# Moving a first chunk load, half of a sine table and a late chunk split in a paged-attention kernel

**Profiler page.** The page is one execution under the profiler, slowest core; times in us unless marked ns, Lnnn a source line. Parts: engine busy times, 40 slices in busy tenths (PEclk is TensorE's granted clock), DMA queues, the critical chain, the costliest instruction groups (busy, mean ns, idle before and its releaser), DMA issues.

```text
span 2385.1 us, 59477 instructions
## 1 busy us (share of the span) xinstructions
PE 2294.8 (96%) x15361; PEld 2067.9 (87%) x15361; DVE 1743.4 (73%) x5982; ACT 1287.4 (54%) x2984; POOL 1102.3 (46%) x1335
## 2 busy tenths in 40 slices
PE   4799999999999999999999999999999999999996
PEld 3789999998989999999898999999898999999981
DVE  7677777777777777777777777777777777777767
ACT  4455555555555555555555555555555555555545
POOL 2445445445445444544544544544645544544450
PEclk7899999999999999999999999999999999999999
DMA  8777777778877777777877777777878767777753
GB/s 271 222 205 227 215 221 215 210 214 239 237 236 219 214 214 215 221 220 227 239 234 215 220 209 215 222 221 214 237 241 231 213 203 209 204 204 203 205 161 128
DMA packets 723842, 516.80 MB, mean 217 GB/s; under 512 B 82400, under 2 KB 648816, under 8 KB 723696
## 3 DMA queue, kind: packets, MB, share of 16 engines
q1 hardware_dynamic: 538176, 310.38, 44.9%
q0 software_dynamic: 37408, 134.78, 18.7%
q10 hardware_dynamic: 148112, 70.06, 10.5%
HBM read 475.59 MB, written 39.32 MB: 216 GB/s over the span
## 4 chain that ended last, share of the span: by engine, by line
PE 85%; DVE 5%; SPq 4%; issue 2%; ACT 2%; ACTq 1%; DMA 1%; POOL 0%; DVEq 0%; POOLq 0%
PE pF L1256 33%; PE pO L1348 18%; PE pS L1256 15%; PE pPT L1329 9%; PE pO L1349 4%; PE pQ L1301 3%; SPq L357 2%; PE pPN L1330 2%; DVE PB L978 1%; ACT PB L759 1%; ACTq L357 1%; DVE QU L1023 1%; SPq L353 0%; DVE QU L1012 0%; SPq L369 0%
## 5 line engine op out<-in xcount | busy, mean ns | idle before, releaser
L759 ACT ACTIVATE PB<-PB,BIAS 128x544 f32<-128x544 f32 x512 | 384.1, 750 | 646.1 <-DVE BIAS L978 645.6
L978 DVE CUSTOM_DVE_ANT_0 PB<-pS,MASK 128x544 f32<-128x544 f32 x512 | 369.8, 722 | 304.3 <-PE pS L1256 300.1
L1348 PEld LDWEIGHTS pO<-PTS,VV 128*128 128x128 f32 x4096 | 526.3, 192 | 75.1 <-DVE OTL L966 44.1
L1348 PE MATMUL pO<-PTS,VV 128*128 128x128 f32 x4096 | 547.1, 277 | 31.0 <-DVE OTL L966 30.3
L618 POOL DMA_INDIRECT VV<-in_vc,IDXC x256 | 263.6, 1030 | 568.1 <-PE pO L1349 356.4
L1256 PE MATMUL pS<-KK,QTH 128*128 128x288 f32 (+1 forms) x2048 | 458.3, 313 | 3.3 <-DMA KK<-kd 1.6
L639 POOL TENSOR_TENSOR RSTD<-RV,EXPO 128x4 f32<-128x4 f32 (+1 forms) x192 | 181.2, 944 | 449.4 <-DVE RV L1016 449.4
L1256 PE MATMUL pF<-WH,XH 128*128 128x512 f32 x768 | 315.5, 411 | 22.0 <-DVE WL L966 12.6
L1329 PE MATMUL pPT<-IDENT,PB 128*128 128x128 f32 x2048 | 333.7, 286 | 2.3 <-DVE PB L993 2.3
L651 POOL TENSOR_TENSOR QU<-QU,TAB 128x512 f32<-128x512 f32 (+1 forms) x192 | 266.2, 1387 | 136.1 <-DVE QU L1023 136.0
L1256 PEld LDWEIGHTS pS<-KK,QTH 128*128 128x128 f32 x2048 | 323.5, 192 | 4.3 <-issue 4.0
(11 more groups left out here) (110 smaller groups left out, 4003.8 us busy)
## 6 DMA issues: line engine op xcount, KB each, us to landing
KK<-kd SPq DMA_DIRECT2D x3080, 64.0 KB
KK<-kd ACTq DMA_DIRECT2D x1016, 64.0 KB
accd<-ACC SPq DMA_DIRECT2D x64, 256.0 KB, 3.4
XR<-in_xT SPq DMA_DIRECT2D x63, 256.0 KB, 3.3
kd<-KOUT SPq DMA_DIRECT2D x25, 512.0 KB, 3.3
ACC<-accd SPq DMA_DIRECT2D x48, 256.0 KB
STAGE<-in_wqkv SPq DMA_DIRECT2D x13, 512.0 KB
KIN<-in_kT SPq DMA_DIRECT2D x25, 256.0 KB, 4.4
```

The lines of the kernel that those rows point to most:

```text
L759: nc.scalar.activation(PB[:, u % 2, :], PB[:, u % 2, :], ACT.Exp, bias=BIAS[:, u:u + 1], scale=-1.0, accum_out=RSUM[:, u:u + 1]).then_inc( ...
L978: nc.vector.tensor_tensor_reduce(out=PB[:, u % 2, :], in0=pSC, in1=MASK[:, u // 2 % 2, :], scale=SCALE, scalar=3e38, op0=ALU.add, op1=ALU.min,
L1348: mm(pO[:, 0:P], VV[:, b, k, hk * D:(hk + 1) * D], PTS[:, u % 2, k, :], start=(k == 0), stop=False)
```

**Old kernel.**

| | before |
|---|---|
| median of 3 runs | 2389.66 us (2388.34 to 2392.62) |
| profiled execution, its own time | 2386.95 us |
| its span in the trace | 2385.1 us |
| TensorE busy, share of the span | 2294.8 us, 96% |
| VectorE, ScalarE, GpSimd busy | 73%, 54%, 46% |
| mean granted TensorE clock, share of full speed | 0.988 |

**Computes.**

```python
# x: (64, 32, 512); 32 query heads, 8 key heads, head size 128; 16 pages of 32 keys per batch
q, k, v = x @ Wq.T, x @ Wk.T, x @ Wv.T
q, k = rope(rmsnorm(q, q_norm_w), pos), rope(rmsnorm(k, k_norm_w), pos)   # pos = cache_seqlens + arange(32)
k_all = concat([k_cache[block_table], k]); v_all = concat([v_cache[block_table], v])
probs = softmax(where(valid, q @ k_all.T / sqrt(128), -1e30))
x = x + (probs @ v_all) @ Wo.T
x = x + (gelu(x_masked @ W_sess[session] + b_sess[session]) @ W2 + b2) * time_mask
```

**Change tried.** Tile 0's chunk (KIN) is asked for in the set-up, behind the first half of the sine table. The second half of the angles is computed on VectorE in slots 0 to 3 of tile 0, in the buffer STAGE that later holds Wo, and its sines on ScalarE in slot 4; its store, the session loads and the first load of Wo follow in tile 0 on the sync queue. ScalarE evicts the first two projections ahead of the first sines, and GpSimd loads values after the rotations. In tile 14 the chunk is split in slots 2 and 3 rather than 4 and 5, and ScalarE copies transposed queries ahead of weight units.

```diff
+ANGLES_AT = {0: range(0, 3), 1: range(3, 5), 2: range(5, 7), 3: range(7, 9)}
@@ sync, set-up
-            trig_out(0)
-            sp.wait_ge(v_xl, 1)
-            load_x(sp, 1)
             sp.wait_ge(v_place, NP)
             sp.wait_ge(d_kd, CHUNKS * 16)
             load_k(sp, 0, 0, 0, 0, NPP // 2)
+            sp.wait_ge(v_xl, 1)
+            load_x(sp, 1)
             load_k(sp, 0, 0, 1, 0, NPP)
-            trig_out(1)
+            trig_out(0)
+            sp.dma_start(KIN[:, :], kT[AHEAD]).then_inc(d_kin[AHEAD], 16)
+            load_k(sp, 0, 0, 2, 0, NPP)
             for i in range(2):
-                sp.wait_ge(d_tabs[i], 32)
+                sp.wait_ge(d_tabs[i], 16)
             sp.wait_ge(g_rope, 3)
             load_tab(1)
             sp.sem_inc(s_step, 1)
-            load_k(sp, 0, 0, 2, 0, NPP)
-            sp.wait_ge(v_wl, 5)
-            load_wo(0, 0)
...
@@ sync, tile
-                if c is not None and par == 0:
+                if c is not None and par == 0 and known(T) != 0:
...
                     store_k(sp, c, KOUT[:, :, :, :, :])
                 if known(t) == 0:
                     load_wo_kin(p, 2)
+                if known(T) == 0:
+                    trig_out(1)
...
+                    for i in range(2):
+                        sp.wait_ge(d_tabs[i], 32)
+                    sp.sem_inc(s_step, 1)
+                    load_wo(0, 0)
                 if ahead or nxt:
                     keys(p1, T + 1, t1, 2)
@@ gpsimd, set-up
-            pool.wait_ge(v_kl, CHUNKS)
-            load_v(0, 0, 0)
             rsqrt(0, 0)
...
             rope(0, 2)
+            pool.wait_ge(v_kl, CHUNKS)
+            pool.wait_ge(d_kd, CHUNKS * 16)
+            load_v(0, 0, 0)
             load_v(0, 0, 1)
@@ scalar, set-up
+            for j in range(2):
+                projected(0, j, 0, start=True)
             act.wait_ge(v_kl, CHUNKS)
             trig(0)
-            for j in range(3):
-                projected(0, j, 0, start=True)
+            projected(0, 2, 0, start=True)
...
-            act.wait_ge(v_angle, 2)
-            trig(NT // 2)
+            xh(1)
             qth(0, 2, 0)
-            xh(1)
@@ scalar, tile
+                    if first and u == 4:
+                        act.wait_ge(v_angle, 2)
+                        trig(1)
...
-                    if u == 4 and par == 0 and c is not None:
+                    if u == (2 if ahead == 1 else 4) and par == 0 and c is not None:
                         kh(c)
...
+                    if ahead or nxt:
+                        for j in thirds("turn", u):
+                            qth(T + 1, j, 1 - par)
                     if ahead <= 1 and nxt:
                         for k in HIGH[ahead][u]:
                             wh(p + 1, k)
-                    if ahead or nxt:
-                        for j in thirds("turn", u):
-                            qth(T + 1, j, 1 - par)
@@ vector, set-up
-            angles(NT // 2, NT // 2)
-            dve.wait_ge(a_sin, 6)
+            dve.wait_ge(a_sin, 4)
             link(nc.vector.memset(PN[:, :, :], 0.0))
+            xl(1)
             qtl(0, 2, 0)
-            xl(1)
@@ vector, tile
                     norm(T, u)
+                    if first and u in ANGLES_AT:
+                        angles(1, ANGLES_AT[u])
...
-                    if u == 5 and par == 0 and c is not None:
+                    if u == (3 if ahead == 1 else 5) and par == 0 and c is not None:
                         kl(c)
```

More of the change, by code:

```diff
@@ L118, in cond_resid_kernel @@
         IDXW = sb("IDXW", [P, NT], U32)
-        ANG = PTS[:, :, :, :].rearrange("p i k n -> p (i k n)")
-        TURNS = PN[:, :, :].rearrange("p u k -> p (u k)")
-        TRIG = VV[:, 2:4, :, :].rearrange("p b k c -> p b (k c)")
+        ANG = PTS[:, :, :, :].rearrange("p i k n -> p (i k n)")[:, 0:NT // 2 * HALF]
+        TURNS = PN[:, :, :].rearrange("p u k -> p (u k)")[:, 0:NT // 2 * HALF]
+        TRIG = VV[:, 2:4, :, :].rearrange("p b k c -> p b (k c)")[:, :, 0:NT // 2 * HALF]
         KIN0 = VV[:, :, :, :].rearrange("p b (a k) c -> p (b a) (k c)", k=2)
@@ L452, in _, with trig_out @@
             load_k(sp, 0, 0, 0, 0, NPP // 2)
+            sp.wait_ge(v_xl, 1)
+            load_x(sp, 1)
             load_k(sp, 0, 0, 1, 0, NPP)
-            trig_out(1)
+            def trig_out(n):
+                h = NT // 2
+                for i in range(2):
+                    sp.wait_ge(a_sin, 3 + 2 * n + i)
+                    src = TRIG[:, i, :] if n == 0 else STAGE[:, i, :]
+                    sp.dma_start(tabd[n * h:(n + 1) * h, :, 1 - i, :].rearrange("t p f -> p t f"),
+                                 src.rearrange("p (t f) -> p t f", f=HALF)).then_inc(d_tabs[i], 16)
+            trig_out(0)
+            sp.dma_start(KIN[:, :], kT[AHEAD]).then_inc(d_kin[AHEAD], 16)
+            load_k(sp, 0, 0, 2, 0, NPP)
             for i in range(2):
-                sp.wait_ge(d_tabs[i], 32)
+                sp.wait_ge(d_tabs[i], 16)
             sp.wait_ge(g_rope, 3)
@@ L461, in _ @@
             sp.sem_inc(s_step, 1)
-            load_k(sp, 0, 0, 2, 0, NPP)
-            sp.wait_ge(v_wl, 5)
-            load_wo(0, 0)
-            sp.dma_start(SESS[:, :], sess_b, allow_slow_non_contiguous=True).then_inc(e_sess, 16)
-            for b in range(BT):
-                sp.dma_start(SESSC[b * S:(b + 1) * S, :], sess_c[b, :].partition_broadcast(S)).then_inc(e_sess, 16)
             def keys(p, T, t, b, lo=0, hi=NPP):
@@ L564, in tile @@
                     load_wo_kin(p, 2)
+                if known(T) == 0:
+                    trig_out(1)
+                    sp.dma_start(SESS[:, :], sess_b, allow_slow_non_contiguous=True).then_inc(e_sess, 16)
+                    for b in range(BT):
+                        sp.dma_start(SESSC[b * S:(b + 1) * S, :], sess_c[b, :].partition_broadcast(S)).then_inc(e_sess, 16)
+                    for i in range(2):
+                        sp.wait_ge(d_tabs[i], 32)
+                    sp.sem_inc(s_step, 1)
+                    load_wo(0, 0)
                 if ahead or nxt:
@@ L613, in load_v @@
                 if b >= 2 and known(T) == 0:
-                    pool.wait_ge(d_tabs[b - 2], 32)
+                    pool.wait_ge(d_tabs[b - 2], 16)
                 pool.sem_inc(g_step, 1)
@@ L678, in _ @@
             rope(0, 2)
+            pool.wait_ge(v_kl, CHUNKS)
+            pool.wait_ge(d_kd, CHUNKS * 16)
+            load_v(0, 0, 0)
             load_v(0, 0, 1)
-            pool.wait_ge(d_kd, CHUNKS * 16)
             for b in range(2):
@@ L829, in _, with trig @@
                 first_wh(k)
[L831 to L836, removed]
+            def trig(n):
+                a, r = (ANG, TURNS) if n == 0 else (STAGE[:, 0, :], STAGE[:, 1, :])
+                sin, cos = (TRIG[:, 0, :], TRIG[:, 1, :]) if n == 0 else (a, r)
+                nc.scalar.activation(sin, a, ACT.Sin).then_inc(a_sin, 1)
+                nc.scalar.activation(cos, r, ACT.Sin, bias=HALF_PI[:, 0:1], scale=-1.0).then_inc(a_sin, 1)
             act.wait_ge(v_angle, 1)
@@ L1066, in first_kl, with angles @@
                 minus(kout(k)[:, :, :, 1, :], by_page(KIN0[:, k, :]), kout(k)[:, :, :, 0, :]).then_inc(v_kl, 1)
[L1068 to L1082, removed]
+            def angles(n, steps=range(9)):
+                a, r = (ANG, TURNS) if n == 0 else (STAGE[:, 0, :], STAGE[:, 1, :])
+                h = NT // 2
+                for i in steps:
+                    if i == 0:
+                        link(nc.vector.tensor_tensor(a.rearrange("p (t f) -> p t f", t=h),
+                                                     LENP[:, n * h:(n + 1) * h].unsqueeze(2).to_broadcast([P, h, HALF]),
+                                                     FREQ.unsqueeze(1).to_broadcast([P, h, HALF]), ALU.mult))
+                    elif i == 1:
+                        link(nc.vector.tensor_scalar(r, a, 1.0 / (2 * math.pi), None, ALU.mult))
+                    elif i in (2, 3):
+                        link(nc.vector.tensor_scalar(r, r, ROUND if i == 2 else -ROUND, None, ALU.add))
+                    elif i < 7:
+                        link(nc.vector.scalar_tensor_tensor(out=a, in0=r, scalar=-TURN_PARTS[i - 4], in1=a, op0=ALU.mult, op1=ALU.add))
+                    elif i == 7:
+                        link(nc.vector.tensor_scalar(a, a, PI_DOWN, -PI_DOWN, ALU.min, ALU.max))
+                    else:
+                        link(nc.vector.scalar_tensor_tensor(out=r, in0=a, scalar=-1.0, in1=a, op0=ALU.mult, op1=ALU.max))
+                        dve.sem_inc(v_angle, 1)
@@ L1093, in _ @@
             link(nc.vector.tensor_scalar(LENP, LENI, TOK[:, 0:1], None, ALU.add))
-            angles(0, NT // 2)
+            angles(0)
             dve.wait_ge(d_page, 16)
```

**Estimate beforehand.** TensorE, busy almost without a break from tile 2, was taken as the bound. 14.5 us won less costs gave net 11, plus 3 at pair changes: 2389.7 - 14 = 2375.7 us; predicted 2376, between 2367 and 2384.

**Outcome.** About level: a run takes 0.29% more time than it did.

The changed kernel takes 2396.62 us, median of 8 runs (2393.92 to 2400.71), against 2389.36 us for the kernel before on the same chip (8 runs, 2386.44 to 2392.62). The ratio is 1.0029 with a 95% interval of 1.0020 to 1.0039: it is slower by about 7 us. Its profiled execution took 2395.44 us, with a span of 2393.6 us.

A forecast was written before the change was run, and what follows sets the result against it.

The forecast's parts named there:

- a relief of 1 us at each of the three pair changes: Head pair changes: moving chunk and queries relieves TensorE's wait, but the weight unit's DMA sets the end; 3 us in all.
- The 9.48 us wait of tile 0: Tile 0, before a value product: TensorE's 9.48 us wait goes once the chunk is asked for in the set-up.
- the XL wait: Before the projection's first matmul: 3.57 us wait for XL(1), behind the angles' second half; 3 us counted as won.
- the slow matmuls: Tile 0: the eight matmuls after each long wait are slow (2.07 us); 2 us counted back.
- the sines: Tile 0, slot 4: two sines bring table loads of 1.28 us each way; 1.5 us was let show.
- Wo's late first load: Sync queue: Wo's first load moves behind the angles' store, so tile 1 may wait for it; 2 us lost.
- the strongest way to end slower: Angle steps lengthen slots 0 to 3 by 8 us, sines cost 4, Wo 8 in tile 1: 2395 us; slower 0.05.
- The angle steps: Tile 0, slots 0 to 3: steps (2.15 us for three of nine) run mostly in VectorE's idle time.
- TensorE's longest wait at the first change: Each pair change: TensorE waits 3.17 us, with ScalarE held by a late weight unit and VectorE loaded by the chunk's subtraction.

**Why the prediction was wrong.**

**The main cause of the slower time is the chunk of tile 14.** I took its move from slots 4 and 5 to slots 2 and 3, with the earlier copies of queries, for a relief of 1 us at each of the three pair changes. With the chunk's move alone undone the kernel takes 2390.0 us (ratio 1.0003 to the kernel before, 0.9995 to 1.0012) instead of 2396.62 us (1.0029, 1.0020 to 1.0039): it costs 6.6 us where I forecast 3 won. The step that failed: I looked at what the copy and the subtraction free in slots 4 to 6, and not at when their input comes. The chunk is asked for inside the same tile, behind sixteen key loads:

```profile
1699.45 0.43 SPq L515 DMA_DIRECT2D KIN<-in_kT  x1
```

At this third change ScalarE came to it 1.6 us later, and it landed 5.2 us after it was asked for. In slots 4 and 5 ScalarE found it there; in slot 2 it waited 1.64, 0 and 3.67 us. What stands behind the copy in ScalarE's program was late too: units 2 and 3 (blocks of the next pair's weights) were copied 24.4 us after tile 14's start, where the kernel before had copied them after 21.9 us. Each later unit is asked for when an earlier one is split, and the third change grew from 75.75 to 81.27 us. With the chunk asked for at the head of the tile and split in the same early slots, the waits are gone, those units are copied 21.9 us after the start again, and the kernel takes 2392.21 us. So by the medians the wait is most of it; whether the early slots cost the last 2 us is open. How much is lost behind the wait differs: in the changed kernel with five small session loads moved out of tile 0, a wait of 4.11 us made the third change 79.08 us long.

**The 9.48 us wait of tile 0 did go, and I counted it as time won.** With 3 us for the XL wait (3.57 us) and 2 us for the slow matmuls I summed 14.5 us, and took 1.5 us off for the sines and 2 us for Wo's late first load. Tile 1 did start 9.3 us earlier. It then took 47.18 us, not 38.74 us, and gave 8.4 us back. The step that failed is the belief that TensorE's waits in tile 0 lie on the path that sets the end. What the runs show instead is that the loads which tile 1 needs came hardly earlier. In the changed kernel the sync queue, 5 us ahead in tile 0, did the store and the loads that were moved there, and reached the 24 key loads of tile 1 at 89.26 us, before at 89.28 us, and Wo's heads 3 and 4 behind them at 101.65 us, before at 102.99 us. Tile 2 started at 131.60 us, before at 132.47 us, and two kernels with the same code so far were later than that at all three places (tile 2 at 134.66 and 135.46 us). With tile 0's chunk early and nothing else changed these heads were asked for at 103.00 us and the kernel took 2390.51 us, against 2389.3 us: removing the wait of 9.5 us bought nothing. Two smaller terms went the same way. The XL wait of 3.57 us is gone, but TensorE then waited 4.62 us for the first keys, where it had waited 1.57 us. And slow matmuls turned up in tile 1 instead: TensorE's mean granted clock there was 0.93 of full speed, before 0.99, and it was busy 39.2 us for the tile, before 36.6 us.

**Was it Wo's first load, moved back from 63.23 to 87.60 us?** I had named it, with 8 us lost in tile 1, as one of three costs in the strongest way to end slower, and ScalarE did wait 4.22 us for it. But the kernel before with nothing but tile 0's chunk asked for early, where this load stays early, keeps no gain either; there ScalarE waits 4.72 us for heads 3 and 4 instead. With heads 3 to 5 put ahead of batch 3's key loads as well, the waits for Wo are gone and a wait of 2.79 us for the sine table of the next tile stands in their place, behind the same key loads; that kernel took 2389.08 us. So no one load was found to be the limit: in each order that was tried, what stood late in the queue was waited for. It was shown that the early chunk alone buys nothing, and that lifting Wo in the queue turns a wait for Wo into one for the table. Not shown is how much of it is the queue's own issues (12.19 us for 24 key loads, about 0.5 us each) and how much the transfers: with the five session loads taken off the queue it waited 5.7 us for the sine table's store, and Wo was asked for no earlier. The changed kernel itself with Wo's first load early was not run.

The Trainium skill's page "DMA: Bandwidth & Descriptors" (section "Anatomy of one DMA — SWDGE (gpsimd) path") says of DMAs that GpSimd issues that a semaphore wait is served on the issuing sequencer, ahead of the dispatch, and not by the DMA engines. On the sync engine's queue the trace agrees: with those five loads gone, that wait of 5.7 us for one store stood before every later load of the queue.

**What was right, and what was luck.** The angle steps cost little in slots 0 to 3 (two took 1.41 us; the four slots took 18.0 us, before 18.2 us). The two table loads and sines fell into one slot of 6.69 us, where the slot before took 4.08 us, against the 1.5 us that I let show. The copy of queries ahead of weight units neither won nor lost: with it, and the chunk in slots 4 and 5, tiles 14 and 15 take 76.09, 76.15 and 75.53 us, before 76.19, 76.46 and 75.75 us. So the copies gave no relief of their own. I had also taken 3.17 us, TensorE's longest wait at the first change, for all three; at the other two it was 2.33 and 2.67 us. The 2395 us of my strongest way to end slower came close to the measured 2396.62 us by luck: its terms were longer slots 0 to 3, the sines and Wo, and nothing at the pair changes, where the 6.6 us were lost.

**What to carry to other kernels.**

Before work is moved earlier in a tile, look up when its input is asked for and when it lands; a wait on an engine that feeds a serial chain of loads can be paid again further down. A long wait of the busiest engine is worth only what the next limit leaves: follow the loads that the next stage needs back through the queue that issues them, and see whether they come earlier as well. If they don't, the wait moves and does not shrink.

**What the runs showed of the hardware that was not expected.**

- The same subtraction of 128x512 took 0.69 us on VectorE in slot 3 and 1.78 us in slot 5, where GpSimd was at a subtraction of its own (two took 3.21 us there); the median of the 25 such subtractions of the kernel before was 1.22 us.
- One load of 256 KB into the buffer KIN (a chunk of keys or a head of Wo) took from 2.9 to 6.7 us from issue to landing in the kernel before (median 4.2). In the changed kernel ScalarE came to tile 14's chunk 3.6 us after it was asked for at both the first and the second pair change; it waited 1.64 us more at the first and not at all at the second.
